# Graph attention: planes of equal width, signals per set of tiles, a one-buffer table, and count scatters in other places

### What is the reference?

```python
def _gat(x, src, dst, W, a_src, a_dst, b, concat, n):
    h = (x @ W).reshape(n, H, C)
    s_src, s_dst = (h * a_src).sum(-1), (h * a_dst).sum(-1)
    e = leaky_relu(s_src[src] + s_dst[dst], 0.2)
    m = segment_max(e, dst, num_segments=n)
    ex = exp(e - m[dst])
    denom = segment_sum(ex, dst, num_segments=n)
    alpha = ex / (denom[dst] + 1e-16)
    out = segment_sum(h[src] * alpha[:, :, None], dst, num_segments=n)
    return (out.reshape(n, H * C) if concat else out.mean(axis=1)) + b

h   = relu(_bn(_gat(x, C=16)));  enc = _gat(h, C=32)
h2  = relu(_bn(_gat(enc, C=16))); dec = _gat(h2, C=64)
# third network, 5 steps: m = h_all[src, etypes]; a = segment_sum(m, dst); h = gru(a, h)
```

### What was edited?

The weights and the maxima, formerly a separate buffer of 40 columns per tile with a matmul of its own, go into the gathered rows: columns 0 to 7 hold the weights, columns 8 on the features, and 8 columns in the last plane the maxima. A row is then cut into planes of equal width (2 x 72, 3 x 100, 5 x 112). TensorE's signal is sent once per set of tiles. The turns of the next group's scores and maxima have another place in TensorE's order. The table has one buffer and four stores; weights and batch-norm vectors are loaded earlier. Of the count scatters 60 stand behind each pass, after its last tile, and 566 within the fourth pass.

```diff
+        PLANES = {16: (72, 2, 64), 32: (100, 3, 64), 64: (112, 5, 96)}
+        STORES = ((0, 8), (8, 8), (16, 8), (24, 1))
+            M, NPL, MX = PLANES[C]
+            S, R = {16: (4, 3), 32: (2, 3), 64: (2, 2)}[C]
...
             def vector_edge_weights(gi):
-                v.tensor_tensor(out=pm[:, b, 0:n, 0:8], in0=ps[7][:, 256:256 + 8 * n]...
+                v.tensor_tensor(out=rows[:, :, 0:8], in0=ps[6][:, 0:8 * n]...
...
+            def vector_edge_prepare(gi):
+                hs = halves(gi)
+                vector_edge_scores(gi)
+                vector_edge_onehot(*hs[0])
+                vector_edge_logits(gi)
+                if len(hs) > 1:
+                    vector_edge_onehot(*hs[1])
+
             def vector_pass():
+                vector_edge_prepare(0)
                 for gi in range(NGR):
-                    hs = halves(gi)
-                    vector_edge_scores(gi)
-                    vector_edge_onehot(*hs[0])
-                    vector_edge_logits(gi)
-                    if len(hs) > 1:
-                        vector_edge_onehot(*hs[1])
                     vector_edge_weights(gi)
+                    if gi + 1 < NGR:
+                        vector_edge_prepare(gi + 1)
...
             def tensor_tile(...):
-                for i in range(na):
-                    t.matmul(fb[:, 128 * i:128 * i + 128], gbr[:, tile % RT, 8 + 128 * i:136 + 128 * i], oh, ...)
-                t.matmul(db, pm[:, b, k, :], oh, start=True, stop=True).then_inc(*tile_mm.one())
+                for i in range(NPL):
+                    o = pl[i // 4][:, 128 * (i % 4):128 * (i % 4) + 128]
+                    mm = t.matmul(o, gbr[:, tile % RT, M * i:M * i + M], oh, start=True, stop=True)
+                if tile % S == S - 1 or tile == NT - 1:
+                    mm.then_inc(*tile_mm.one())
...
             def tensor_pass():
                 tensor_turn_scores(0)
                 tensor_turn_back(0)
                 for gi in range(NGR):
-                    for k in range(GR[gi][1]):
-                        tensor_tile(gi, k)
-                        if k == 7:
-                            tensor_turn_scores(gi + 1)
-                        if k == 12:
-                            tensor_turn_back(gi + 1)
+                    c, n = GR[gi]
+                    if gi + 1 < NGR:
+                        tensor_turn_scores(gi + 1)
+                    for k in range(n):
+                        tensor_tile(c + k)
+                        if k == 11 and gi + 1 < NGR:
+                            tensor_turn_back(gi + 1)
...
             def gpsimd_pass():
-                        if c >= RT:
-                            g.wait_ge(tile_mm.sem, tm0 + c - RT + 1)
+                        if c >= RT and c % S == 0:
+                            g.wait_ge(tile_mm.sem, tm0 + set_of(c - RT))
                         g.indirect_dma_start(out=gbr[:, c % RT, ...], ...)
-                    if layer == 3:
-                        scatter_counts(390 + 6 * gi, 396 + 6 * gi)
+                        if layer == 3:
+                            scatter_counts(180 + 566 * c // NT, 180 + 566 * (c + 1) // NT)
+                g.wait_ge(*tile_out.now())
                 if layer < 3:
-                    scatter_counts(130 * layer, 130 * layer + 130)
+                    scatter_counts(60 * layer, 60 * layer + 60)
                 else:
-                    scatter_counts(390 + 6 * NGR, NT)
+                    scatter_counts(746, NT)
...
             def tensor_merge_slots():
-                        for i in range(na):
+                        for i in range(NPL):
-                            mm = t.matmul(ps[3 + b % 2][:, 0:nout], A5[:, i, 128 * b:128 * b + 128],
-                                          ident[:, :] if dst is None else sel[C], ...)
+                            mm = t.matmul(ps[3 + b % 2][:, 0:nout], A5[0:M, i, 128 * b:128 * b + 128],
+                                          sel[C][0:M, nout * i:nout * i + nout], ...)
```

More of the change, by code:

```diff
@@ L101, in build @@
         ew = acc4[:, 1, 1536 + NT:1536 + 2 * NT]
-        cst = sb("cst_s", [128, 992])
-        hx = {16: cst[0:8, 0:128], 32: cst[0:8, 128:384], 64: cst[0:8, 384:896]}
-        sel = {32: cst[:, 896:928], 64: cst[:, 928:992]}
+        cst = sb("cst_s", [128, 1676])
+        hx = {16: cst[0:8, 0:144], 32: cst[0:8, 144:444], 64: cst[0:8, 444:1004]}
+        sel = {16: cst[:, 1004:1260], 32: cst[:, 1260:1356], 64: cst[:, 1356:1676]}
         endT = sb("endT", [128, NT])
-        small = sb("small", [128, 256])
+        small = sb("small", [128, 240])
         onec = sb("onec", [128, 1])
         cfl = sb("cfl", [SP, 2])
-        frow = sb("frow", [8, 2, SP])
+        aux = sb("aux", [128, 2 * SP])
+        frow = aux[0:8, :].rearrange("p (a q) -> p a q", a=2)
         node = sb("node", [128, NB], I32)
[L111 to L115, removed]
+        relS = small[:, 208:240]
+        winS = aux[0:1, 100:132].bitcast(I32)
+        first2, low = aux[:, 0:NB].bitcast(I32), aux[:, NB:2 * NB].bitcast(I32)
+        fpair = aux[:, 50:100].rearrange("p (b k) -> p b k", k=2)
         ne = arena[0:SP, 9000:9000 + SL]
@@ L637, in build, with sync_weights @@
         gpsimd_l0()
+        L = "L1_gnn_"
+        gat_w = dsig("gat_w")
+        def sync_weights(kin, C, W_in, as_in, ad_in):
+            HC = 8 * C
+            s.dma_start(wl[0:kin, 0:HC], W_in[:, :]).then_inc(*gat_w.one())
+            for o, x in ((512, as_in), (1024, ad_in)):
+                s.dma_start(wl[:, o:o + HC], x.rearrange("h c -> (h c)").partition_broadcast(128)).then_inc(*gat_w.one())
         def vector_l0_end():
@@ L702, in build @@
         norm_and_transpose()
+        s.wait_ge(*mark["mlp", 3])
+        sync_weights(64, 16, I[L + "We1"], I[L + "as_e1"], I[L + "ad_e1"])
         barrier()
@@ L800, in gat @@
             dtb = dram(name + "_d", (NP, 8))
-            hb = [arena[:, j * RW:(j + 1) * RW] for j in range(4)]
-            pr = arena[0:kin, 4 * RW:4 * RW + HC]
-            wa = arena[0:kin, 4 * RW + HC:4 * RW + HC + 16]
+            hb = arena[:, 0:NB * RW].rearrange("p (b f) -> p b f", f=RW)
+            pr = arena[0:kin, NB * RW:NB * RW + HC]
+            wa = arena[0:kin, NB * RW + HC:NB * RW + HC + 16]
+            CB = 512 // HC
+            chunks = [(b0, min(CB, NB - b0)) for b0 in range(0, NB, CB)]
             sco = ps[4][:, 0:16 * NB].rearrange("p (b k) -> p b k", k=16)
@@ L815, in gat @@
                 x.sent for x in (scale_mm, scaled, turned, turn_out, slot_hot, slot_mm, slot_add))
-            tab0 = [x.sent for x in tab]
             g0 = [x.sent for x in gat_g]
             l0 = [x.sent for x in lists_g]
-            w0_, d0_, sc0, b0_ = (x.sent for x in (gat_w, gat_d, gat_sc, gat_b))
-            ii0, io0, ib0 = ini_in.sent, ini_out.sent, ini_back.sent
+            d0_, sc0, b0_ = (x.sent for x in (gat_d, gat_sc, gat_b))
+            weights = gat_w.now()
+            ii0, io0, ib0, tab0 = ini_in.sent, ini_out.sent, ini_back.sent, tab.sent
             def sync_table():
-                s.dma_start(w, W_in[:, :]).then_inc(*gat_w.one())
-                s.dma_start(av, as_in.rearrange("h c -> (h c)").partition_broadcast(128)).then_inc(*gat_w.one())
-                s.dma_start(dv, ad_in.rearrange("h c -> (h c)").partition_broadcast(128)).then_inc(*gat_w.one())
                 if layer == 0:
@@ L830, in sync_table @@
                 s.dma_start(dtb.rearrange("(b p) h -> p b h", p=128), sdn[:, :, :]).then_inc(*gat_d.one())
[L831 to L834, removed]
+                s.wait_ge(*mark["row_s"])
+                for b0, n in STORES:
+                    for i, (c0, m) in enumerate(chunks):
+                        if c0 < b0 + n and c0 + m > b0:
+                            s.wait_ge(*mark["row_h", i])
+                    s.dma_start(ht[128 * b0:128 * (b0 + n), :].rearrange("(b p) f -> p b f", p=128),
+                                hb[:, b0:b0 + n, :]).then_inc(*tab.one())
                 s.wait_ge(ini_in.sem, ii0 + 16 * 7)
@@ L850, in vector_table @@
                 v.wait_ge(*t2v.next())
-                v.tensor_copy(ssn[:, :, :], sco[:, :, 0:8]).then_inc(*V.one())
                 v.tensor_copy(sdn[:, :, :], sco[:, :, 8:16]).then_inc(*V.one())
                 mark["scores"] = V.now()
[L854 to L861, removed]
+                v.tensor_copy(hb[:, :, 0:8], sco[:, :, 0:8]).then_inc(*V.one())
@@ L862, in vector_table @@
+                mark["row_s"] = V.now()
+                for i, (b0, n) in enumerate(chunks):
+                    if i % 2:
                         v.wait_ge(*t2v.next())
-                        v.tensor_copy(hb[j][:, 8:RW], ps[j][:, 0:HC]).then_inc(*V.one())
-                        mark["row_h", b] = V.now()
-                v.memset(ACC[:, 0:(na + 1) * SPL], 0.0).then_inc(*V.one())
+                        v.tensor_copy(hb[:, b0:b0 + n, 8:RW],
```

(181 more changed lines are left out.)

55 lines of the change are left out of this document (23 added, 32 removed).

### Where does the old version spend its time?

The page is one execution under the profiler, slowest core; times in us unless marked ns, Lnnn a source line. Parts: engine busy times, 40 slices in busy tenths (PEclk is TensorE's granted clock), DMA queues, the critical chain, the costliest instruction groups (busy, mean ns, idle before and its releaser), DMA issues. The chain is left out here.

```text
span 10682.4 us, 121430 instructions
## 1 busy us (share of the span) xinstructions
PE 7742.2 (72%) x43607; PEld 5668.9 (53%) x43607; DVE 4083.8 (38%) x8077; ACT 1998.4 (19%) x4972; POOL 6650.4 (62%) x5804
## 2 busy tenths in 40 slices
PE   4666479995687765999837777775899999962232
PEld 4555445553455543555425555553679778942222
DVE  6565333335344444333353334345220221133333
ACT  0000022231233321222213333332010110010000
POOL 5777477778777787777778888888100000027776
PEclk7555555555778875555568888886689888965556
DMA  5555432220333321222224444442469667821111
GB/s 174 185 173 182 52 57 57 57 61 17 92 98 97 96 69 29 57 58 57 46 65 126 126 126 122 128 121 52 179 244 374 241 241 290 328 74 24 24 24 24
DMA packets 452816, 1241.60 MB, mean 116 GB/s; under 512 B 158564, under 2 KB 234341, under 8 KB 412243
## 3 DMA queue, kind: packets, MB, share of 16 engines
q1 hardware_dynamic: 215190, 744.11, 19.5%
q0 software_dynamic: 237024, 489.72, 19.0%
HBM read 1096.04 MB, written 137.35 MB: 115 GB/s over the span
## 5 line engine op out<-in xcount | busy, mean ns | idle before, releaser
L1072 PE MATMUL ps<-pool 128*128 128x128 f32 x12896 | 2885.6, 356 | 69.5 <-DVE pool L992 69.2
L1072 PEld LDWEIGHTS ps<-pool 128*128 128x128 f32 x12896 | 2158.5, 236 | 893.8 <-issue 780.1
L442 POOL DMA_INDIRECT pool<-t,ACC x806 | 864.0, 1072 | 2265.9 <-DVE ACC L1491 2020.6
L1074 PE MATMUL ps<-pool 128*40 128x128 f32 x6448 | 1746.5, 365 | 0.0
L461 PE MATMUL ps<-pool 128*65 128x128 f32 (+1 forms) x3224 | 678.0, 395 | 1202.2 <-DVE pool L1498 567.0
L1019 ACT ACTIVATE ACC<-ps 128x256 f32 (+1 forms) x2418 | 1018.8, 421 | 2367.2 <-PE ps L1074 2363.4
L461 PEld LDWEIGHTS ps<-pool 128*65 128x65 f32 (+1 forms) x3224 | 604.5, 212 | 1265.5 <-issue 1097.5
L1095 POOL DMA_INDIRECT pool<-d_h,srcT_s x806 | 1099.6, 1364 | 245.6 <-issue 192.3
L725 POOL DMA_INDIRECT cnt_d<-pool x806 | 1028.4, 1276 | 256.5 <-issue 255.8
L1095 POOL DMA_INDIRECT pool<-b_h,srcT_s x806 | 950.9, 1180 | 245.5 <-issue 148.9
L442 POOL DMA_INDIRECT pool<-i_x,srcT_s x806 | 844.9, 1048 | 317.0 <-issue 245.0
(11 more groups left out here) (255 smaller groups left out, 7278.6 us busy)
## 6 DMA issues: line engine op xcount, KB each, us to landing
ACC<-cnt_d SPq DMA_DIRECT2D x206, 1600.0 KB, 8.9
pool<-cnt_d SPq DMA_DIRECT2D x104, 1600.0 KB, 8.9
cnt_d<-pool SPq DMA_DIRECT2D x31, 3200.0 KB, 15.5
pool<-key_d SPq DMA_DIRECT2D x62, 832.0 KB, 7.2
pool<-seg_d SPq DMA_DIRECT2D x204, 64.5 KB
pool<-i_x,srcT_s POOLq DMA_INDIRECT x806, 5.6
pool<-a_h,srcT_s POOLq DMA_INDIRECT x806
cnt_d<-pool POOLq DMA_INDIRECT x806
```

Of the source, the lines that this page charges most:

```text
L442: g.indirect_dma_start(out=gb[b][:, k, :], out_offset=None, in_=table, in_offset=bass.IndirectOffsetOnAxis(ap=idx[:, c:c + 1], axis=0)).th ...
L1072: t.matmul(fb[:, 128 * i:128 * i + 128], gbr[:, tile % RT, 8 + 128 * i:136 + 128 * i], oh, start=True, stop=True)
L1074: t.matmul(db, pm[:, b, k, :], oh, start=True, stop=True).then_inc(*tile_mm.one())
```

### What were the times without the change?

| | us |
|---|---|
| median of 3 runs | 10681.72 (10676.48 to 10682.97) |
| the profiled execution, its own time | 10683.99 |
| its span in the trace | 10682.4 |
| TensorE matmul busy | 7742.2 (72%) |
| GpSimd busy | 6650.4 (62%) |
| VectorE busy | 4083.8 (38%) |
| ScalarE busy | 1998.4 (19%) |

### Did it help?

The kernel now needs 6.3% more time.

The changed kernel takes 11353.02 us (median of 8 runs, 11346.48 to 11363.43) against 10679.24 us before (8 runs, 10660.57 to 10682.97): ratio 1.0634, 95% interval 1.0622 to 1.0645. It is slower by 674 us. The profiled execution spans 11351.3 us, 668.9 more than before.

The account below looks back on a forecast made before the run. GpSimd was taken to bound the stretch changed; 340 (scatters) + 300 (waits) + 30 (fourth combine) - 20 (gaps) = +650 us, near 11330, stated as 11300 us, 8 in 10 between 11000 and 11450, slower 0.93.

Parts of the forecast that it names:

- GpSimd as the bound of every pass: All four layers' passes: GpSimd's queue sets the pace, the idles before its gathers and scatters being fixed costs, not waits.
- 260 more scatters at 1.30 us each, 340 us: Fourth layer's pass: 260 scatters added to GpSimd's queue, at 1.00 + 0.30 us each, lengthen it by about 340 us.
- Little to win in the gaps (-20 us): Gaps behind the first three passes: fewer scatters give little back since needed scores come late; -20 us for the three.
- the 10 us they were given: First gap: earlier weight loads gain some 10 us, and the extra plane in the combine loses as much.
- The wait at each group's head, 5 to 7 us, 300 us in all: Fourth pass: TensorE's new order delays each group's first gather by 5 to 7 us in 50 groups, 300 us.
- forecast 2.4: Part of the wait in the fourth pass: 2.4 us until the last gather of group g+1 has landed.
- forecast 3 to 5.5 us for the tiles: Part of the same wait: TensorE multiplies two tiles, estimated at 3 to 5.5 us depending on its clock.
- The fourth combine with five planes, +30 us: Combine behind the fourth pass: five planes instead of four cost 30 us more.
- 640 were forecast: Growth of the fourth pass: 340 us for the added scatters and 300 us for the waits.

### Why was the prediction right?

The main cause of the measured 674 us: the fourth attention layer's pass runs at the pace of GpSimd's queue, and the change gives that queue 260 more scatters there and a wait at the head of every group. Putting back the number of scatters alone (306 in the pass, still spread over the gathers) took 316 us off; putting the changed number at the ends of the groups alone took 346 us off; with number and place both as before, and all else as changed, the kernel took 10706 us, ratio 1.0015 to the kernel before. That the forecast came so near is in part luck: several smaller terms were off or missing, and cancelled.

- GpSimd as the bound of every pass: right. In the first pass TensorE's busy time fell from 99.66 to 46.46 us in 100 us, and the pass only from 1102.0 to 1097.8 us.
- 260 more scatters at 1.30 us each, 340 us: right in kind, sized a little high. Putting the 260 back measured 316 us with the scatters spread over the gathers and 301 us with them at the groups' ends, 1.16 to 1.22 us each; the pass alone became 328 and 321 us shorter. Both comparisons also put 210 scatters back into the gaps and 50 behind the pass, and take away the wait for a pass's last tile before them.
- Little to win in the gaps (-20 us): right that taking scatters out gives almost nothing back, but the sign is wrong. The three gaps grew by 13.5 us in all: the first and third shrank by 4.8 and 2.2 us, the second grew by 20.5. With all scatters put back the second was still 20.1 us longer than before, so that growth comes from other parts of the change; which, no run shows, nor whether the earlier loads gained the 10 us they were given. Between passes the next layer's scores are what comes last; without the scatters GpSimd stood idle for 242.5 us waiting for them, time that 210 scatters had used at almost no cost before.
- The wait at each group's head, 5 to 7 us, 300 us in all: right. 49 gathers waited 6.74 us on average (5.62 to 7.78), and the idle before the pass's gathers rose by 315 us. The parts of one wait of 7.65 us: 2.35 us until the last gather has landed (forecast 2.4), some 0.3 us to pack it, and 5.0 us until TensorE has turned the scores and done two tiles at a granted clock of 0.50 (forecast 3 to 5.5 us for the tiles, for which it gave no row). How much of this is due to the signal, which now comes only after the second tile, no run separates.
- What the forecast did not see: undoing TensorE's order alone gave back 247 us, not 315, because GpSimd's gathers and scatters then took 82 us longer in all. Some 51 us of that came beside small VectorE operations that had run in the wait before, some 33 us as longer holds by the large multiplications. With the changed number of scatters at the groups' ends the wait went too, without such a rise. And the wait depends on what stands behind a group's last gather: six scatters hide it whole, so that with the scatters there the new order costs next to nothing.
- The fourth combine with five planes, +30 us: the number fits, the cause only in part. From the last gather to the counts' first matmul it grew by 30.7 us, but with TensorE's order alone put back by 19.0 us: some 12 us belong to the order, which leaves TensorE further behind when the gathers end (its last products were copied 36.3 us after them, 22.4 us with the order put back). No run isolates the fifth plane.
- The 24.6 us lost before the first gather were not forecast, and their cause stays open; the first three passes, faster by 18.0 us, and the rest, by 4.1, made up for most of it.

The terms added up to 11330 us, stated as 11300; the measured 11353 us lies 23 us above the one and 53 us above the other. The fourth pass grew by 622.2 us where 640 were forecast, and the misses elsewhere partly cancel.

### What carries over to other kernels?

Work that is moved out of a gap must have a place where its engine has slack: the gaps here were free for GpSimd, since another chain ended them last (without the scatters it stood idle there for 242.5 us), and the pass was not. In a queue that is worked in order, filler belongs at the point where the queue would wait, between a group's last request and the next group's first, not spread evenly. And with a ring of two groups, a consumer that must see group g+1 before it begins group g turns the ring into a strict alternation; the order of a consumer's work has to be read together with the ring's depth.

### What did the runs show of the hardware?

GpSimd's indirect DMAs (gathers and scatters) are held up by VectorE instructions that run beside them. In the changed kernel, on the timeline:

```profile
6522.28 0.97 POOL L1129 DMA_INDIRECT pool<-d_h,srcT_s  x1 [0.30 <-issue]
6522.43 8.76 DVE L1014 TENSOR_TENSOR pool<-pool 128x4096 f32<-128x4096 f32 x2
6523.55 4.12 POOL L1129 DMA_INDIRECT pool<-d_h,srcT_s  x1 [0.30 <-issue]
6527.98 4.07 POOL L735 DMA_INDIRECT cnt_d<-pool  x1 [0.30 <-issue]
6532.36 0.97 POOL L1129 DMA_INDIRECT pool<-d_h,srcT_s  x1 [0.30 <-issue]
```

Two multiplications of some 4.4 us each hold one gather and one scatter for 4.12 and 4.07 us; without such a neighbour each takes 0.94 to 1.00 us. The gather at 6522.28, which began 0.15 us before the first multiplication, was not held. So it is in the whole pass: 98 gathers and scatters began within a multiplication, took over 3 us and ended 0.81 to 0.86 us behind the end of one; 50 others overlapped one but had begun before it (one 0.01 us after its start), and took 0.94 to 0.99 us. The Trainium skill, "SBUF — State Buffer", section "Who interferes with whom", says that a VectorE instruction with two inputs in SBUF contends with a GpSimd instruction that reads SBUF; it calls the shared ports an exclusive lock. The trace agrees with a lock rather than a slowdown: the ends of the held instructions follow the ends of the multiplications. The page also says that an earlier probe saw no stall of DMAs beside such instructions; here the indirect ones stall, and the measurement decides. So the cost of a GpSimd instruction depends on what VectorE does at that moment: with TensorE's order alone put back, the same gathers and scatters cost 82 us more, though their number had not changed.
